# Gate stage of a layer kernel: two of its seven product banks are split so that six PSUM banks serve it instead of four

## The chip, the cores and the metric

The kernel runs on all 8 cores of one Trainium2 chip, one batch element on each core, with no exchange between the cores. The metric is the device time in microseconds (us) of the slowest core.

## The reference, cut to what matters

One layer: layer norm with modulation, linear attention, an MLP with GELU, and then a quantised gated MLP. The change lies in the last part.

```
gate = silu(_bitlinear(x, w_gate))          # [4096, 1024] x [1024, 4096] on each core
up   = _bitlinear(x, w_up)
out  = _bitlinear(gate * up, w_down)
# _bitlinear: x quantised to int8 levels by its row maximum, w to {-1, 0, 1}
```

## The kernel before, in words

The gated MLP runs over 4096 rows as NT = 32 tiles of 128 rows. The **gate stage** has a loop over i = 0..15 (two row tiles, one called XA, one XB) and inside it over j = 0..3 (512 + 512 columns of the hidden 4096); k = 4i + j numbers the 64 steps. In each step TensorE (`PE`) does two things:

- The gate product of a 2 x 2 block arrangement in Strassen-Winograd form, seven products of 4 matmuls each (`g_product`, line 1281, 128x128 by 128x512), in the order X<-A11, V<-S2, W<-S1, Z<-S3, X<-A12 (added to the first), V<-S4, Z<-A22. X, V, Z, W are the PSUM banks P4, P5, P0, P6. Each product steps the semaphore g_p.
- Four up products of 8 matmuls each (line 1332), U0 to U3, alternately into the banks P1 and P2. U0 and U1 use XA, U2 and U3 XB. Each waits (on f_p) for the reader of the product two before it.

So V and Z take two products in every step, and the second one waits for the reader of the first.

The readers, in the order in which their engines hold them:

- ScalarE (`ACT`): x_copy (X to gE, line 2380), w_copy (W to gF, 2386), silu11 (X to gS, 2392), silu_in on gK, gE and gF (2404), and between them quantisation of the previous tiles (`quant`, 2414), preparation of the next tiles (2316, 2327, 2345) and rounding of the down weights (2355, 2365).
- VectorE (`DVE`): e_sum (V + gE, 1951), h_sum (Z + gE to gH, 1959), c12_sum (V + gK to gK, 1965), c21_sum (Z + gH to gE, 1972). Each of these steps f_c by one, four for each k. After them p_block y = 0..3 (hidden block times up product, 1984) and p_max (1993). The order is written out by hand: at j = 1 the statistics of the next two tiles (y_stats, 1823 and 1824) stand between e_sum and h_sum; at j = 2 y_max (1847) stands between h_sum and c12_sum and waits for GpSimd (`POOL`, lines 961 and 963); at j = 3 p_block 1, p_max 1, p_scale and then x_sum (1876 to 1887) form S1 to S4 for the next i. TensorE's product V<-S2 at j = 0 waits for x_sum 1 (line 1880).
- POOL: gK = gF + gE (970), gF = gF + gH (976), and 961/963 for the next tiles.

After the last step comes the **down stage** (`product`, line 1339), which alternates between the bank sets (P4, P5, P0, P6) and (P1, P2, P3, P7). The gate stage itself writes neither P3 nor P7. P3 took the transposes that gave the first XA and XB ahead of it, and P7 took a part of the stages ahead.

Of the kernel before, what the change touches and what calls it, by code (L numbers as in the profile page):

```python
# [15 lines left out]
AF = mybir.ActivationFunctionType  # L16
ALU = mybir.AluOpType
# [11 lines left out]
def build_nc(ttot=TTOT):  # L29
# [22 lines left out]
    out = nc.dram_tensor("out", [ttot, D], F32, kind="ExternalOutput").ap()  # L52
# [79 lines left out]
    GB11, GB21, GB22, GT1, GT2, GT3, GT4 = range(7)  # L132
# [15 lines left out]
    gE = [at("gE%d" % b, 132 + 2 * b, [128, 512]) for b in range(2)]  # L148
    gF = at("gF", 136, [128, 512])
    gH = at("gH", 138, [128, 512])  # L150
    gK = at("gK", 140, [128, 512])
    gS = at("gS", 142, [128, 512])
# [61 lines left out]
    P = [psal("P%d" % i) for i in range(8)]  # L214
# [3 lines left out]
    PB = [P[4], P[5], P[6], P[0], P[1], P[2]]  # L218
    ORDER7 = (1, 6, 2, 5, 7, 3, 4)
    WB = [(P[4], P[5], P[0], P[6]), (P[1], P[2], P[3], P[7])]  # L220
    UB = [P[1], P[2]]


# [231 lines left out]
    NG = 2 * NT  # L455
# [14 lines left out]
    with nc.Block() as block:  # L470
# [546 lines left out]
        def _(t):  # L1017
# [115 lines left out]
            for c in range(NX):  # L1133
# [4 lines left out]
                for sl, kind in enumerate(slots(c)):  # L1138
# [24 lines left out]
                    elif kind == "v":  # L1163
# [3 lines left out]
                        j, hf = n // 2, n % 2  # L1167
# [111 lines left out]
            def g_product(bank, lhs, j, x, first=True):  # L1279
                for r in range(4):  # L1280
                    mm = t.matmul(out=bank[:], lhsT=lhs[:, r, :], rhs=G7[:, j, x, r, :],  # L1281
                                  start=(first and r == 0), stop=(r == 3),
                                  skip_group_check=not first)
                mm.then_inc(g_p, 1)

            X, V, Z, W = WB[0]
            for i in range(NT // 2):
                XA, XB2 = XAB[i % 2]
                S1, S2, S3, S4 = S4x[i % 2]
                A11, A12, A22 = XA[:, 0:4, :], XA[:, 4:8, :], XB2[:, 4:8, :]  # L1290
                for j in range(4):
                    k = 4 * i + j
                    if j == 0:
                        t.wait_ge(pev_out, 8 * NP + 2 * i + 2)
                    if i == 0:
                        t.wait_ge(w_in[j], 48)
                    if k > 0:
                        t.wait_ge(f_sg, 4 * k - 3)
                    g_product(X, A11, j, GB11)
                    if j == 0:  # L1300
                        t.wait_ge(s_s, 4 * i + 2)
                    if k > 0:
                        t.wait_ge(f_c, 4 * k - 1)
                    g_product(V, S2, j, GT2)
                    if k > 0:
                        t.wait_ge(f_e, 2 * k)
                    else:
                        t.wait_ge(pj_t, 4 * NP - 3)
                    g_product(W, S1, j, GT1)
                    if j == 0:  # L1310
                        t.wait_ge(s_s, 4 * i + 3)
                    if k > 0:
                        t.wait_ge(f_c, 4 * k)
                    else:
                        t.wait_ge(pj_t, 4 * NP - 2)
                    g_product(Z, S3, j, GT3)
                    t.wait_ge(f_e, 2 * k + 1)
                    g_product(X, A12, j, GB21, first=False)
                    if j == 0:
                        t.wait_ge(s_s, 4 * i + 4)  # L1320
                    t.wait_ge(f_c, 4 * k + 1)
                    g_product(V, S4, j, GB22)
                    t.wait_ge(f_c, 4 * k + 2)
                    g_product(Z, A22, j, GT4)
                    for y in range(4):
                        l = 4 * k + y
                        if l >= 2:
                            t.wait_ge(f_p, l - 1)
                        else:
                            t.wait_ge(pj_t, 4 * NP - 1 + l)  # L1330
                        for kc in range(KC):
                            mm = t.matmul(out=UB[l % 2][:], lhsT=(XA, XB2)[y // 2][:, kc, :],  # L1332
                                          rhs=Uw[:, 2 * j + y % 2, kc, :],
                                          start=(kc == 0), stop=(kc == KC - 1))
                        mm.then_inc(f_u, 1)
# [8 lines left out]
            for i in range(NT // 2):  # L1344
                b = i % 2
                A11, A12, S3, A22, S1, S2, S4 = Ap[b]
                X, V, Z, W = WB[b]
                t.wait_ge(a_un, 4 * i + 1)
                if i == 0:
                    t.wait_ge(w_in[0], 48 + 16)  # L1350
                    t.wait_ge(f_sg, 4 * NG - 3)
                elif i == 1:
                    t.wait_ge(f_p, 8 * NT)
                    t.wait_ge(pev_out, 8 * NP + NT)
                else:
                    t.wait_ge(f_y, 4 * (i - 2) + 1)
                product(X, A11, DB11)
                t.wait_ge(s_s, 2 * NT + 4 * i + 3)
                if i == 0:
                    t.wait_ge(w_in[1], 48 + 32)  # L1360
                    t.wait_ge(f_c, 4 * NG - 1)
                elif i >= 2:
                    t.wait_ge(f_c, 4 * NG + 3 * (i - 2) + 2)
                product(V, S2, DT2)
                t.wait_ge(f_e, 2 * NG + i + 1)
                t.wait_ge(a_un, 4 * i + 2)
                product(X, A12, DB21, first=False)
                if i == 0:
                    t.wait_ge(w_in[2], 48 + 32)
                    t.wait_ge(f_e, 2 * NG)  # L1370
                elif i >= 2:
                    t.wait_ge(f_c, 4 * NG + 3 * (i - 2) + 1)
                product(W, S1, DT1)
                if i == 0:
                    t.wait_ge(f_c, 4 * NG)
                elif i >= 2:
                    t.wait_ge(f_c, 4 * NG + 3 * (i - 2) + 3)
                product(Z, S3, DT3)
                if i == 0:
                    t.wait_ge(w_in[3], 48 + 32)  # L1380
                t.wait_ge(s_s, 2 * NT + 4 * i + 4)
                t.wait_ge(w_u, 3 * i + 1)
                product(V, S4, DB22)
                t.wait_ge(w_u, 3 * i + 3)
                t.wait_ge(a_un, 4 * i + 4)
                product(Z, A22, DT4)
# [3 lines left out]
        def _(v):  # L1390
# [557 lines left out]
            def e_sum(k):  # L1948
                v.wait_ge(g_p, 7 * k + 2)
                v.wait_ge(f_e, 2 * k + 1)  # L1950
                v.tensor_tensor(out=gE[k % 2][:], in0=WB[0][1][:], in1=gE[k % 2][:], op=ALU.add
                                ).then_inc(f_c, 1)

            def h_sum(k):
                v.wait_ge(g_p, 7 * k + 4)
                v.wait_ge(f_c, 4 * k + 1)
                if k > 0:
                    v.wait_ge(f_po, 2 * k)
                v.tensor_tensor(out=gH[:], in0=WB[0][2][:], in1=gE[k % 2][:], op=ALU.add
                                ).then_inc(f_c, 1)  # L1960

            def c12_sum(k):
                v.wait_ge(g_p, 7 * k + 6)
                v.wait_ge(f_po, 2 * k + 1)
                v.tensor_tensor(out=gK[:], in0=WB[0][1][:], in1=gK[:], op=ALU.add
                                ).then_inc(f_c, 1)

            def c21_sum(k):
                v.wait_ge(g_p, 7 * k + 7)
                v.wait_ge(f_c, 4 * k + 2)  # L1970
                v.wait_ge(f_po, 2 * k + 1)
                v.tensor_tensor(out=gE[k % 2][:], in0=WB[0][2][:], in1=gH[:], op=ALU.add
                                ).then_inc(f_c, 1)

            def p_block(k, y):
# [112 lines left out]
            for i in range(NT // 2):  # L2088
                k = 4 * i
# [84 lines left out]
        def _(a):  # L2174
# [199 lines left out]
            def x_copy(k):  # L2374
                a.wait_ge(g_p, 7 * k + 1)
                if k >= 2:
                    a.wait_ge(f_p, 4 * (k - 2) + 3)
                else:
                    a.wait_ge(pj_mm, 4 * NP)
                a.activation(out=gE[k % 2][:], in_=WB[0][0][:], func=AF.Identity).then_inc(f_e, 1)  # L2380

            def w_copy(k):
                a.wait_ge(g_p, 7 * k + 3)
                if k > 0:
                    a.wait_ge(f_p, 4 * k)
                a.activation(out=gF[:], in_=WB[0][3][:], func=AF.Identity).then_inc(f_e, 1)  # L2386

            def silu11(k):
                a.wait_ge(g_p, 7 * k + 5)
                if k > 0:  # L2390
                    a.wait_ge(f_p, 4 * k - 3)
                a.activation(out=gS[:], in_=WB[0][0][:], func=AF.Silu,
                             scale=gs[:, k // 4 * 2:k // 4 * 2 + 1]).then_inc(f_sg, 1)

            def silu_in(k, y):
# [51 lines left out]
            for i in range(NT // 2):  # L2447
# [4 lines left out]
                for j in range(4):  # L2452
                    k = 4 * i + j
# [99 lines left out]
```

## Time and profile before

| what | value |
|---|---|
| median of 3 runs | 2864.53 us |
| the three runs | 2864.53, 3078.21, 2855.36 us |
| the profiled execution | 2865.07 us |
| its span on the slowest core (core 3) | 2863.5 us |
| spans of the eight cores | 2842.4 to 2863.5 us |

The span is from the first to the last instruction of a core. 1.6 us of the profiled execution lie outside it. In rows, a duration of a matmul is modelled and longer than the distance between two matmuls; distances are read from the start times. L12 is line 12 of the kernel. "idle before <-X" is the time in which an engine sat idle and what ended it.

### The profile page before, as it was taken

How to read it: one execution, taken by the hardware profiler on the slowest of the kernel's cores; microseconds unless marked ns; L12 is line 12 of the kernel's file. 1: busy time of each engine (PE TensorE's matmuls, PEld its weight loads, DVE VectorE, ACT ScalarE, POOL GpSimd, SP SyncE). 2: the span in 40 equal slices, each digit the busy share in tenths (PEclk: the TensorE clock that was granted, in tenths of full speed). 3: DMA queues.
4: the chain of work that ended last, by engine and by line, in shares of the span. 5: the costliest groups of instructions: out<-in, count | busy, mean ns of one | idle time of the engine just before them, and what ended most of it. 6: DMA issues, size and time to landing. Idle time of an engine off the chain costs nothing.

```text
span 2863.5 us, 53148 instructions; the slowest of 8 cores (2842.4 to 2863.5 us)
## 1 busy us (share of the span) xinstructions
PE 2757.0 (96%) x16602; PEld 1551.7 (54%) x16602; DVE 1966.8 (69%) x3335; ACT 1361.2 (48%) x2285; POOL 515.4 (18%) x548
## 2 busy tenths in 40 slices
PE   5799999899899999999999999999999999999999
PEld 2466666556566667667666544444444444444444
DVE  3488888875566656567666477777777777666565
ACT  1556666564233233323333357777766555633331
POOL 1011111110000000000000245456454443100000
PEclk8999999999999999999999999999999999999999
DMA  9777777576766666466556613333321113645453
GB/s 229 144 182 180 184 184 181 136 158 176 254 190 185 188 200 192 140 177 203 173 165 182 249 56 100 97 118 96 100 87 40 49 52 89 166 127 130 130 133 92
DMA packets 433821, 423.41 MB, mean 148 GB/s; under 512 B 268932, under 2 KB 314116, under 8 KB 431752
## 3 DMA queue, kind: packets, MB, share of 16 engines
q1 hardware_dynamic: 423560, 394.84, 47.8%
q0 software_dynamic: 9984, 25.17, 5.5%
q8 instruction: 138, 2.26, 0.3%
q14 instruction: 139, 1.14, 0.2%
HBM read 303.77 MB, written 108.02 MB: 144 GB/s over the span
## 4 chain that ended last, share of the span: by engine, by line
PE 76%; DMA 8%; DVE 6%; issue 4%; ACT 3%; SPq 2%; DVEq 0%; POOL 0%; ACTq 0%; POOLq 0%
PE P L1332 14%; PE P L1339 14%; PE P L1128 12%; PE P L1224 11%; PE P L1281 11%; PE P L1158 5%; PE P L1110 3%; PE P L1169 2%; DMA prep<-dT 2%; DMA prep<-uT 2%; PE P L1070 2%; DMA Wq<-qT 1%; DMA wm<-wmod 1%; DMA gring<-wmod 1%; ACT Eb L2231 1%
## 5 line engine op out<-in xcount | busy, mean ns | idle before, releaser
L1224 PE MATMUL P<-PJ,hid 128*128 128x512 bf16 x2048 | 449.9, 379 | 1.3 <-ACT hid L2298 1.3
L2298 ACT ACTIVATE hid<-P,fcb_s 128x256 bf16<-128x256 f32 x512 | 214.8, 471 | 444.8 <-PE P L1128 444.8
L1339 PE MATMUL P<-D,Ap 128*128 128x512 fp8e4 x1792 | 387.0, 379 | 0.0
L1224 PEld LDWEIGHTS P<-PJ,hid 128*128 128x128 bf16 x2048 | 199.1, 98 | 234.7 <-issue 3.8
L1339 PEld LDWEIGHTS P<-D,Ap 128*128 128x128 f16 x1792 | 175.3, 98 | 211.6 <-issue 0.4
L874 POOL TENSOR_TENSOR va<-mv,epsc 128x1 f32<-128x1 f32 x96 | 29.3, 305 | 1361.1 <-DVE mv L1475 870.8
L1281 PE MATMUL P<-G,S 128*128 128x512 fp8e4 x1024 | 241.9, 379 | 5.8 <-DVE S L1880 5.8
L1128 PE MATMUL P<-xn2T,FCa 128*128 128x256 bf16 x2048 | 228.6, 274 | 8.4 <-DVE x2r L1797 7.9
L1332 PE MATMUL P<-Uw,XA 128*128 128x512 fp8e4 x1024 | 231.5, 379 | 0.0
L1332 PE MATMUL P<-Uw,XB 128*128 128x512 fp8e4 x1024 | 231.5, 379 | 0.0
L1128 PE MATMUL P<-xn2T,FCb 128*128 128x256 bf16 x2048 | 226.8, 273 | 0.0
L1128 PEld LDWEIGHTS P<-xn2T,FCa 128*128 128x128 bf16 x2048 | 200.7, 98 | 37.6 <-issue 10.4
L1128 PEld LDWEIGHTS P<-xn2T,FCb 128*128 128x128 bf16 x2048 | 200.2, 98 | 24.0 <-issue 0.9
L1993 DVE TENSOR_REDUCE pmx<-pbuf 128x1 f32<-128x512 f32 x256 | 175.2, 684 | 38.7 <-DVE pbuf L1984 37.2
L1763 DVE TENSOR_REDUCE psums<-prep 128x1 f32<-128x512 f32 x192 | 125.4, 681 | 107.3 <-DMA prep<-dT 38.4
L1281 PEld LDWEIGHTS P<-G,S 128*128 128x128 f16 x1024 | 99.2, 98 | 129.3 <-issue 11.7
L1332 PEld LDWEIGHTS P<-Uw,XB 128*128 128x128 f16 x1024 | 100.1, 98 | 121.0 <-issue 0.8
L1332 PEld LDWEIGHTS P<-Uw,XA 128*128 128x128 f16 x1024 | 100.2, 98 | 120.8
L2414 ACT ACTIVATE pqb<-pbuf,pfac 128x1024 int8<-128x1024 f32 x128 | 142.0, 1137 | 21.0 <-DVE pfac L2011 20.4
L970 POOL TENSOR_TENSOR gK<-gF,gE 128x512 f32<-128x512 f32 x64 | 81.2, 1269 | 372.3 <-ACT gF L2386 351.4
L1110 PE MATMUL P<-Wo,amid 128*128 128x512 bf16 x512 | 126.9, 394 | 15.8 <-DMA amid<-amidB 9.7
L1281 PE MATMUL P<-G,XA 128*128 128x512 fp8e4 x512 | 131.4, 379 | 0.0
(173 smaller groups left out, 4446.2 us busy)
## 6 DMA issues: line engine op xcount, KB each, us to landing
prep<-gT SPq DMA_DIRECT2D x128, 256.0 KB, 3.4
prep<-uT SPq DMA_DIRECT2D x128, 256.0 KB, 3.3
x1r<-scr_x SPq DMA_DIRECT2D x64, 512.0 KB, 4.2
xr<-x SPq DMA_DIRECT2D x32, 512.0 KB, 5.0
scr_x<-hb SPq DMA_DIRECT2D x32, 512.0 KB, 3.6
x2r<-scr_x SPq DMA_DIRECT2D x32, 512.0 KB, 6.3
xp<-x SPq DMA_DIRECT2D x32, 512.0 KB, 7.0
scr_x<-xp SPq DMA_DIRECT2D x32, 512.0 KB, 3.8
```

The lines of the kernel that those rows point to most:

```text
L970: g.tensor_tensor(out=gK[:], in0=gF[:], in1=gE[k % 2][:], op=ALU.add).then_inc(f_po, 1)
L1110: mm = t.matmul(out=bank[:], lhsT=amid[c % 2][:, kc, 128 * j:128 * (j + 1)], rhs=Wo[:, kc, 512 * hf:512 * (hf + 1)], start=(kc == 0), stop ...
L1128: mm = t.matmul(out=bank[:, CX * b:CX * b + CX], lhsT=Wt[:, kc, f0:f0 + 128], rhs=xt[:, kc, :], start=(kc == 0), stop=(kc == KC - 1))
L1158: mm = t.matmul(out=bank[:, CX * b:CX * b + CX], lhsT=Wt[:, kc, 128 * fb:128 * (fb + 1)], rhs=xt[:, kc, :], start=(kc == 0), stop=(kc == K ...
L1224: mm = t.matmul(out=bank[:], lhsT=hid[:, (kc + 16) % 32, 128 * j:128 * (j + 1)], rhs=PJ[:, kc, 512 * n:512 * (n + 1)], start=(kc == first) ...
L1281: mm = t.matmul(out=bank[:], lhsT=lhs[:, r, :], rhs=G7[:, j, x, r, :], start=(first and r == 0), stop=(r == 3), skip_group_check=not first)
L1332: mm = t.matmul(out=UB[l % 2][:], lhsT=(XA, XB2)[y // 2][:, kc, :], rhs=Uw[:, 2 * j + y % 2, kc, :], start=(kc == 0), stop=(kc == KC - 1))
L1339: mm = t.matmul(out=bank[:], lhsT=lhs[:, m, :], rhs=rhs[:, m, :], start=(first and m == 0), stop=(m == 15), skip_group_check=not first)
L1763: v.tensor_reduce(out=psums[:, 64 * w + b:64 * w + b + 1], in_=src[:], axis=AX, op=ALU.add, apply_absolute_value=True).then_inc(prep_used, 1)
L1993: v.tensor_reduce(out=pmx[y // 2][:, n:n + 1], in_=pb_[y // 2][:, 512 * n:512 * (n + 1)], axis=AX, op=ALU.max, apply_absolute_value=True). ...
L2298: a.activation(out=hid[:, (oc + 16) % 32, :], in_=bank[:, CX * b:CX * b + CX], func=AF.Gelu, bias=fcb[:, oc:oc + 1]).then_inc(gelu_out, 1)
L2414: a.activation(out=pqb[y][:, 1024 * q:1024 * (q + 1)], in_=pb_[y][:, 1024 * q:1024 * (q + 1)], func=AF.Identity, scale=pfac[y][:]).then_in ...
```

## The change

Two more names join the gate stage's banks: `GBK = (P4, P5, P0, P6, P3, P7)`, taken as X, V, Z, W, R, Q. The product of S4 goes to Q (P7) instead of V, and the product of A22 to R (P3) instead of Z. The order of the seven products, the order of all readers and every size stay. The waits of TensorE follow the new owners of the banks: for k > 0 the S4 product waits for c12_sum of the step before (f_c 4k - 1), and the A22 product for c21_sum of the step before (f_c 4k); until now they waited for e_sum and h_sum of the same step (4k + 1, 4k + 2). The S2 product now waits for e_sum of the step before (4k - 3) and the S3 product for h_sum of the step before (4k - 2), and the first down products for the same two of the last step. c12_sum and c21_sum read Q and R.

```
+    GBK = (P[4], P[5], P[0], P[6], P[3], P[7])
...
-            X, V, Z, W = WB[0]
+            X, V, Z, W, R, Q = GBK
...
                     if k > 0:
-                        t.wait_ge(f_c, 4 * k - 1)
+                        t.wait_ge(f_c, 4 * k - 3)
                     g_product(V, S2, j, GT2)
...
                     if k > 0:
-                        t.wait_ge(f_c, 4 * k)
+                        t.wait_ge(f_c, 4 * k - 2)
                     else:
                         t.wait_ge(pj_t, 4 * NP - 2)
                     g_product(Z, S3, j, GT3)
...
-                    t.wait_ge(f_c, 4 * k + 1)
-                    g_product(V, S4, j, GB22)
-                    t.wait_ge(f_c, 4 * k + 2)
-                    g_product(Z, A22, j, GT4)
+                    if k > 0:
+                        t.wait_ge(f_c, 4 * k - 1)
+                    g_product(Q, S4, j, GB22)
+                    if k > 0:
+                        t.wait_ge(f_c, 4 * k)
+                    g_product(R, A22, j, GT4)
...
-                    t.wait_ge(f_c, 4 * NG - 1)        # down stage, i == 0, ahead of V<-S2
+                    t.wait_ge(f_c, 4 * NG - 3)
...
-                    t.wait_ge(f_c, 4 * NG)            # down stage, i == 0, ahead of Z<-S3
+                    t.wait_ge(f_c, 4 * NG - 2)
...
             def c12_sum(k):
-                v.tensor_tensor(out=gK[:], in0=WB[0][1][:], in1=gK[:], op=ALU.add
+                v.tensor_tensor(out=gK[:], in0=GBK[5][:], in1=gK[:], op=ALU.add
...
             def c21_sum(k):
-                v.tensor_tensor(out=gE[k % 2][:], in0=WB[0][2][:], in1=gH[:], op=ALU.add
+                v.tensor_tensor(out=gE[k % 2][:], in0=GBK[4][:], in1=gH[:], op=ALU.add
```

The other edits rename `WB[0][n]` to `GBK[n]` for the same bank in e_sum, h_sum, x_copy, w_copy and silu11.

## Rows read from the trace of the kernel before

**Rows 1.** The page, busy time by engine: us, share of the span, instructions.

```profile
PE 2757.0 (96%) x16602; PEld 1551.7 (54%) x16602; DVE 1966.8 (69%) x3335; ACT 1361.2 (48%) x2285; POOL 515.4 (18%) x548
```

**Rows 2.** Waits of all engines, 1620 to 2465 us: total us, times, longest.

```profile
PE P L1281 <- DVE gH L1959: 8.6, 15, 0.9
...
PE P L1281 <- DVE S L1880: 5.8, 9, 0.8
...
DVE fm L1847 <- POOL x1r L963: 5.4, 8, 0.7
```

**Rows 3.** Timeline of PE, one undisturbed step: start us, us, what.

```profile
1703.22 1.03 PE L1281 MATMUL P<-G,XA 128*128 128x512 fp8e4 x4
...
1716.17 1.03 PE L1281 MATMUL P<-G,XA 128*128 128x512 fp8e4 x4
```

**Rows 4.** Timeline of PE around the A22 product of i = 2, j = 1.

```profile
1746.43 1.03 PE L1281 MATMUL P<-G,S 128*128 128x512 fp8e4 x4
1747.99 1.02 PE L1281 MATMUL P<-G,XB 128*128 128x512 fp8e4 x4 [0.53 <-DVE gH L1959]
```

**Rows 5.** Timeline of all engines, i = 2, end of j = 1 and j = 2.

```profile
1747.95 0.64 DVE L1965 TENSOR_TENSOR gK<-P,gK 128x512 f32<-128x512 f32 x1
...
1749.26 0.69 DVE L1972 TENSOR_TENSOR gE<-P,gH 128x512 f32<-128x512 f32 x1 [0.67 <-PE P L1281]
...
1750.04 0.72 ACT L2404 ACTIVATE gE<-gE,gs 128x512 f32<-128x512 f32 x1 [0.64 <-DVE gE L1972]
...
1757.89 0.57 ACT L2380 ACTIVATE gE<-P 128x512 f32<-128x512 f32 x1
...
1759.21 1.03 PE L1281 MATMUL P<-G,XA 128*128 128x512 fp8e4 x4
...
1760.99 1.22 DVE L1847 TENSOR_REDUCE fm<-x1r 128x1 f32<-128x1024 f32 x1 [0.68 <-POOL x1r L963]
...
1764.18 0.69 DVE L1984 TENSOR_TENSOR pbuf<-gS,P 128x512 f32<-128x512 f32 x1
...
1765.25 2.97 PE L1332 MATMUL P<-Uw,XB 128*128 128x512 fp8e4 x13
```

**Rows 6.** The same places of i = 7.

```profile
2015.33 1.02 PE L1281 MATMUL P<-G,XB 128*128 128x512 fp8e4 x4 [0.75 <-DVE gH L1959]
...
2031.87 0.69 DVE L1984 TENSOR_TENSOR pbuf<-gS,P 128x512 f32<-128x512 f32 x1
...
2032.70 1.67 PE L1332 MATMUL P<-Uw,XB 128*128 128x512 fp8e4 x7
```

**Rows 7.** Timeline from U2 of j = 3 to the S2 product of the next i.

```profile
1991.93 3.62 PE L1332 MATMUL P<-Uw,XB 128*128 128x512 fp8e4 x16
...
1992.27 0.69 DVE L1984 TENSOR_TENSOR pbuf<-gK,P 128x512 f32<-128x512 f32 x1 [0.18 <-PE P L1332]
...
1995.38 1.03 PE L1281 MATMUL P<-G,XA 128*128 128x512 fp8e4 x4
...
1995.77 1.13 DVE L1880 TENSOR_TENSOR S<-S,XA 128x512 f16<-128x512 f16 x1
...
1997.15 2.75 PE L1281 MATMUL P<-G,S 128*128 128x512 fp8e4 x12 [0.74 <-DVE S L1880]
```

**Rows 8.** Line 1339, the down stage: instructions, then idle time before them.

```profile
L1339 PE MATMUL P<-D,Ap x1792: 376/379/379, 2471.5 to 2858.2; 128*128 128x512 fp8e4 x200
...
  issue: 0.4, 1
```

**Rows 9.** Windows of core 3: length, busy by engine, granted clock, DMA.

```profile
564.00:568.00 4.00, 2.92 (x7) 1.05 (x8) 4.00 (x7) 0.72 (x2) 0.80 (x2) 0.50 0.41 135
...
1624.00:2472.00 848.00, 833.63 (x3845) 373.82 (x3844) 659.78 (x1283) 549.01 (x727) 393.31 (x312) 1.00 0.29 90
```

**Rows 10.** Timeline of PE in the first of these windows.

```profile
565.08 3.57 PE L1110 MATMUL P<-Wo,amid 128*128 128x512 bf16 x8 [6.07 <-DVE Vst L1527]
568.45 2.36 PE L1169 MATMUL P<-Wv,xnT 128*128 128x512 bf16 x8
```

More of the change, by code:

```diff
@@ L1950, in e_sum @@
                 v.wait_ge(f_e, 2 * k + 1)
-                v.tensor_tensor(out=gE[k % 2][:], in0=WB[0][1][:], in1=gE[k % 2][:], op=ALU.add
+                v.tensor_tensor(out=gE[k % 2][:], in0=GBK[1][:], in1=gE[k % 2][:], op=ALU.add
                                 ).then_inc(f_c, 1)
@@ L1958, in h_sum @@
                     v.wait_ge(f_po, 2 * k)
-                v.tensor_tensor(out=gH[:], in0=WB[0][2][:], in1=gE[k % 2][:], op=ALU.add
+                v.tensor_tensor(out=gH[:], in0=GBK[2][:], in1=gE[k % 2][:], op=ALU.add
                                 ).then_inc(f_c, 1)
@@ L2379, in x_copy @@
                     a.wait_ge(pj_mm, 4 * NP)
-                a.activation(out=gE[k % 2][:], in_=WB[0][0][:], func=AF.Identity).then_inc(f_e, 1)
+                a.activation(out=gE[k % 2][:], in_=GBK[0][:], func=AF.Identity).then_inc(f_e, 1)
             def w_copy(k):
@@ L2385, in w_copy @@
                     a.wait_ge(f_p, 4 * k)
-                a.activation(out=gF[:], in_=WB[0][3][:], func=AF.Identity).then_inc(f_e, 1)
+                a.activation(out=gF[:], in_=GBK[3][:], func=AF.Identity).then_inc(f_e, 1)
             def silu11(k):
@@ L2391, in silu11 @@
                     a.wait_ge(f_p, 4 * k - 3)
-                a.activation(out=gS[:], in_=WB[0][0][:], func=AF.Silu,
+                a.activation(out=gS[:], in_=GBK[0][:], func=AF.Silu,
                              scale=gs[:, k // 4 * 2:k // 4 * 2 + 1]).then_inc(f_sg, 1)
```

## The prediction, made before the changed kernel ran

> **What bounds the kernel now.** I read the page first: TensorE is busy 96% of the span, VectorE 69%, ScalarE 48% [rows 1]. So the kernel ends when TensorE has worked off its list, and a change that leaves the list alone can only gain what TensorE sits idle, in the stage it touches. The second view is therefore the list of waits, cut to the gate stage (1624 to 2472 us). TensorE has two entries in it: 15 waits for h_sum (gH, line 1959), 8.6 us in all, and 9 for x_sum (S, line 1880), 5.8 us [rows 2]. That is the whole prize. The same two totals stand in the waits of all eight cores, so what is gained here is gained on the slowest one too.
>
> A second route gives the same size. An undisturbed step runs from 1703.22 to 1716.17, 12.95 us for its 60 matmuls, 0.216 us each [rows 3]. The window of the stage, 848 us long, holds 3845 matmuls [rows 9]; at 0.2158 these make 829.9 us. 18.1 us are lost. How much is that of waits? Idle time is counted from the modelled end of a matmul, 1.03 us after the start of four, while the next could have started after 0.86. So each wait costs its idle time and 0.17 us: the A22 product starts 1.56 us after the S4 product, 0.70 later than it could, with 0.53 shown as idle [rows 4]. For h_sum this is 8.6 + 15 x 0.17 = 11.1 us; for x_sum 5.8 + 9 x 0.17 = 7.3 us. Together 18.4, as good as all of it.
>
> **The change part by part.**
>
> *A22 into its own bank.* All 15 waits for h_sum stand at j = 1 of i = 0 to 14, where y_stats comes between e_sum and h_sum on VectorE. The A22 product now waits for c21_sum of the step before, which ran at 1749.26 [rows 5], 11 us ahead of the next A22 product (one step of 12.95 after 1747.99). The 15 waits go: 11.1 us, if nothing else is late.
>
> *What is late next.* After A22 come U0 and U1, which need p_block of the previous step, long done. c21_sum sat 0.67 us waiting for the A22 product [rows 5]. It can now start as soon as c12_sum is through, which began at 1747.95 with 0.64: about 1748.60 in place of 1749.26, 0.66 earlier. c12_sum itself does not move, since h_sum, the two aggregates and c12_sum run back to back. silu on gE waited 0.64 for c21_sum and moves 0.64 to 0.66 with it [rows 5]. Behind it ScalarE works without a gap down to the normalisation of the next tiles (line 2316), which starts POOL's line 961, and POOL's line 963 behind it ends the 0.68 us that y_max waits at j = 2 [rows 5]. So this whole chain of helpers moves forward by 0.66 and TensorE by 0.70.
>
> *Two tight places on that chain.* First, x_copy of j = 2, which releases the A12 product: it ends at 1757.89 + 0.57 = 1758.46, and the A12 product starts at 1759.21 [rows 5]. Slack 0.75, after the change 0.71. It holds. Second, U2 of j = 2 waits for p_block 0 of its own step, which y_max has pushed back: p_block 0 ends at 1764.18 + 0.69 = 1764.87, U2 starts at 1765.25 [rows 5]. Slack 0.38, then 0.34. It holds too. At i = 7 it does not: p_block 0 ends at 2031.87 + 0.69 = 2032.56 and U2 starts at 2032.70, at once behind it, and there TensorE would move by 0.75 + 0.17 = 0.92, its helpers by 0.66, a difference of 0.26 [rows 6]. I take 0.3 us off for this one. Sum: 11.1 - 0.3 = 10.8 us.
>
> *S4 into its own bank.* TensorE shows no wait for e_sum (line 1951) [rows 2]. Gain 0. Its cover is the A12 product, 0.86 us, and if that had been thin the two waits would have come together anyway.
>
> *The waits of the S2 and S3 products, and those at the head of the down stage*, move to earlier events of the previous step. They show no wait before [rows 2, 8]. 0. Nothing new is queued behind a later event: every wait in the diff is on an event that comes earlier than the one it replaces, except the S4 and A22 products at k > 0, whose new events are of the step before.
>
> *The banks P3 and P7.* In the gate stage the trace doesn't show them. The nearest row is the down stage, where every second i runs on P1, P2, P3 and P7, with 0.379 us as median and longest, and 0.4 us of idle time in one place [rows 8]. So a write to them costs nothing more; bounds 0 and, if that 0.4 were all theirs, 0.4 us once. I take 0.
>
> *The waits for x_sum stay.* They are tied to TensorE itself: p_block 1 of j = 3 waits for U1 (0.18 idle), which ends where U2 begins, 1991.93; then p_max, p_scale and x_sum 1 start at 1995.77, and the S2 product starts at 1997.15 where 1995.38 + 0.86 = 1996.24 was possible [rows 7]. If TensorE comes earlier, all of this comes earlier. Bounds: 0 and 7.3 us gained; I take 0, by this chain.
>
> By the profiled execution: 2865.1 - 10.8 = 2854.3 us, with a span of 2863.5 - 10.8 = 2852.7. The median of the runs shown (2864.5) is 0.5 under the profiled time. Forecast **2853.7 us**, 0.4% faster. A measurement of this kernel can tell about 2% from no change, so this is no change by that measure.
>
> A rule speaks against this. The stage's waits are removed by giving a product a second bank, and the trace says that they are waits for a bank's reader [rows 4]. The Trainium skill (TensorE: Matmul & The Clock Gate, "HAM oscillation — how this bites in real kernels") reports a kernel in which added PSUM double-buffering gave no further gain, 126.6 against 125.5 us. By that rule the time would stay at 2864.5, which is the first rival's upper end; the kernel there waited on something else than its banks, here the row names the bank's reader.
>
> **The rivals.**
>
> *1. The wait only moves.* If the helpers did not move with TensorE, the 0.70 gained at j = 1 would meet p_block 0 at U2 of j = 2 with 0.38 of slack: 0.32 us and more given back in each of the steps where y_max is late. Its wait for POOL stands 8 times in the list of waits, 5.4 us [rows 2], so 8 x 0.32 = 2.6 us, which gives 2856.3. If x_copy and the S2 product were late as well, up to all 10.8 would go, 2864.5. For it: ScalarE has no gap between 1750 and 1758. Against it: the chain starts at c21_sum, which waits for TensorE by name [rows 5].
>
> *2. The x_sum waits shrink too*, because VectorE at the end of i has less to catch up: 10.8 + 7.3 = 18.1 us, 2846.4. Against it: the 0.18 us of waiting for U1 in rows 7 shows VectorE even with TensorE there.
>
> *3. Slower: the clock falls in the gate stage.* Price: at a granted clock of 0.50 (1.2 GHz) eight matmuls with 512 columns took 568.45 - 565.08 = 3.37 us, 0.421 each in place of 0.216 [rows 9, 10]; TensorE had been idle for 6.07 us before. Each us spent so loses about half a us. 22 us of it would eat the gain, 136 us (2 x (57.3 + 10.8)) would make the kernel 2% slower. If a tenth of the stage fell so, 85 us, the loss would be 42 us less the 10.8 gained: 2896. Against it: the stage is granted 1.00 through all its 848 us, with its waits no longer than 0.9 us [rows 2, 9].
>
> By a rule of the Trainium skill (same page, "A second HAM failure mode: psum-queue depth-cycling") a kernel that cycled through PSUM banks had its clock go back and forth; six banks in place of four would then be worse and rival 3 would hold. The trace speaks against it, since the stage cycles through four gate banks and two up banks now at 1.00 [rows 9].
>
> *4. The change does not take hold*: the events of the step before turn out late, and the wait for h_sum is replaced by one for c21_sum. Then 2864.5. The distance of 10 us between them makes this improbable.
>
> **How the numbers follow.** Forecast (15 waits gone, x_sum's stay, 2852 to 2856): 0.78. Rival 1: 0.12, rival 2: 0.05, rival 3: 0.03, rival 4: 0.02. Two of the runs shown and the profiled one go from 2855.4 to 2865.1, so the measured level itself is open by some 9 us: from the lowest, 2855.4 - 10.8 = 2844.6; rival 2 gives 2846.4. For the low end 2842. The high end takes in rivals 1 and 4 at 2864.5 to 2865.1: 2866. Faster by over 2% needs 57 us where 18.4 are idle: 0.01. Slower by over 2%: rival 3 in its strong form, with what the third run's 3078 leaves open: 0.03. Within 2%: 0.96.
>
> **What the profile after would show.** No entry "DVE gH L1959" (or its new line) among TensorE's waits; the A22 product 0.86 us after the S4 product at every j = 1; c21_sum at j = 1 straight behind c12_sum, without the 0.67 us of waiting for TensorE; the x_sum waits unchanged at 9 times and 5.8 us; U2 at j = 2 of i = 7 some 0.3 us late behind p_block (gS), and nowhere else by more than 0.1; the stage 10.8 us shorter; granted clock 1.00 in it. I would be wrong if a new entry "DVE pbuf" or "ACT gE" of over 2 us appeared among TensorE's waits, if the S entry changed by over 2 us, or if the stage's clock fell.

## The result, and the profile after

| | before | after |
|---|---|---|
| median of 12 runs each | 2864.72 us | 2851.32 us |
| lowest run | 2855.36 us | 2845.57 us |
| profiled execution, its longest span | 2865.07, 2863.5 us | 2848.30, 2846.8 us |
| gate stage, first gate product to first down product | 847.4 us | 836.4 us |

The ratio is 0.996 with a 95% interval of 0.9949 to 0.9971, a gain of 8.3 to 14.6 us on 2864.72. The forecast 10.8 lies in it. The gain is larger than the comparison is uncertain, and far inside the 2% within which the kernels count as the same. Each list of twelve holds three runs of over 2890 us, in a slower state of the chip, which the ratio leaves out.

The stage's length is the sharpest measure here, as it leaves out what varies ahead of the stage. It is read from two rows of a kernel: the first start of the gate product of A11 (first matmul, XA) and the first start of the down product. Before, 1624.1 to 2471.5 us. After, from the lists of instructions of lines 1282 and 1342 (us: first and last start at the end):

```profile
L1282 PE MATMUL P<-G,XA x512: 379/379/379, 1618.2 to 2445.8; 128*128 128x512 fp8e4 x171
L1342 PE MATMUL P<-D,Ap x1792: 376/379/379, 2454.6 to 2841.4; 128*128 128x512 fp8e4 x200
```

2454.6 - 1618.2 = 836.4, 11.0 us less. This holds on every core: in the two profiled executions the stage takes 847.4 us on all eight cores before and 836.4 to 836.5 after. The list of waits in the stage, which had 15 for gH and 9 for S [rows 2], has for TensorE, from 1600 us on:

```profile
PE P L1282 <- DVE S L1883: 5.7, 9, 0.8
PE P L1207 <- ACT xq L2330: 1.1, 1, 1.1
```

The second lies ahead of the stage. The 15 waits for h_sum are gone and none came in their place in this list; the 9 for x_sum are as they were. The window of the stage shows the granted clock at 1.00 (the number ahead of the last two), as before [rows 9]:

```profile
1618.00:2455.00 837.00, 831.18 (x3844) 374.89 (x3843) 659.38 (x1283) 547.72 (x727) 393.32 (x312) 1.00 0.29 91
```

Next the timeline of all engines at the end of j = 1, i = 6, the counterpart of [rows 4, 5], which show i = 2:

```profile
1949.95 1.03 PE L1282 MATMUL P<-G,S 128*128 128x512 fp8e4 x4
...
1950.77 0.67 DVE L1962 TENSOR_TENSOR gH<-P,gE 128x512 f32<-128x512 f32 x1
1950.81 1.03 PE L1282 MATMUL P<-G,XB 128*128 128x512 fp8e4 x4
...
1951.55 0.64 DVE L1968 TENSOR_TENSOR gK<-P,gK 128x512 f32<-128x512 f32 x1
...
1952.11 0.68 DVE L1975 TENSOR_TENSOR gE<-P,gH 128x512 f32<-128x512 f32 x1
...
1952.91 0.71 ACT L2407 ACTIVATE gE<-gE,gs 128x512 f32<-128x512 f32 x1
```

The A22 product (XB) starts 0.86 us after the S4 product where it took 1.56, while h_sum is only beginning. c21_sum starts 0.56 after c12_sum where it was 1.31, without its 0.67 of waiting for TensorE, and silu on gE without waiting for it. So TensorE's start has moved, and with it that of the helpers.

### The profile page after: what moved, and what is told of

It reads as the page before. It is cut to its first block, busy times and chain, and to the rows that moved or that the text cites. A ratio compares the mean times of both kernels' runs of the same rounds, so it can differ in the third digit from the quotient of the medians.

```text
span 2846.8 us, 53146 instructions; the slowest of 8 cores (2837.0 to 2846.8 us)
## 1 busy us (share of the span) xinstructions
PE 2754.7 (97%) x16602; PEld 1553.3 (55%) x16602; DVE 1968.4 (69%) x3335; ACT 1360.0 (48%) x2285; POOL 515.1 (18%) x548
## 4 chain that ended last, share of the span: by engine, by line
PE 86%; DMA 4%; ACT 3%; DVE 3%; issue 2%; SPq 1%; POOL 0%; DVEq 0%; ACTq 0%; POOLq 0%
PE P L1129 15%; PE P L1335 15%; PE P L1225 14%; PE P L1342 14%; PE P L1282 13%; PE P L1159 5%; PE P L1111 3%; PE P L1170 2%; PE P L1071 1%; DMA Wq<-qT 1%; DMA wm<-wmod 1%; ACT Eb L2234 1%; PE P L1033 1%; DMA gring<-wmod 1%; DMA amid<-amidB 1%
```

## The experiments

All ratios are to the kernel before, run on the same chip; "stage" is read as above. Each wait in the list costs TensorE its idle time and 0.17 us, since idle time is counted from the modelled end of a matmul (1.03 us after the start of four, where 0.86 would do); the expectations call these 0.17 us restart. Where the text says "by start times", it is the distance between the starts of two matmuls less 0.216 us, which also shows delays too short for the list.

| run | stage us | TensorE's waits in the stage: us, times | ratio, interval |
|---|---|---|---|
| before | 847.4 | gH 8.6, 15; S 5.8, 9 | |
| the change | 836.4 | S 5.7, 9 | 0.9960 (0.9949 to 0.9971) |
| A22 bank only | 836.6 | S 5.8, 9 | 0.9961 (0.9949 to 0.9973) |
| S4 bank only | 847.4 | gH 8.6, 15; S 5.8, 9 | 0.9996 (0.9982 to 1.0010) |
| six banks, waits back | 847.4 | gH 8.6, 15; S 5.8, 9 | 1.0002 (0.9991 to 1.0012) |
| x_sum early | 834.9 | pbuf 4.4, 8 | 0.9970 (0.9957 to 0.9982) |
| h_sum first, four banks | 846.2 | S 5.8, 9; gE 5.6, 8; pbuf 1.8, 8 | 0.9993 (0.9983 to 1.0004) |
| x_sum early, four banks | 847.3 | gH 14.6, 22 | 1.0008 (0.9995 to 1.0021) |
| x_sum early, p_scale later | 834.0 | pbuf 1.6, 7; gE 0.4, 1 | 0.9957 (0.9938 to 0.9976) |
| the same, y_max later | 847.4 | pbuf 13.3, 16; gE 0.6, 2 | 0.9992 (0.9979 to 1.0005) |
| the change again | 836.5 | S 5.7, 9 | 0.9958 (0.9942 to 0.9974) |

**Which half of the change works.** Run e1_a22_only:

```
-                    if k > 0:
-                        t.wait_ge(f_c, 4 * k - 1)
-                    g_product(Q, S4, j, GB22)
+                    t.wait_ge(f_c, 4 * k + 1)
+                    g_product(V, S4, j, GB22)
```

c12_sum reads V again, and the S2 product of the next step, in the down stage too, waits for it (f_c 4k - 1).

> Only the A22 product gets a bank of its own (P3); the S4 product goes back to V and waits for e_sum of its own step. If the whole gain is the wait for h_sum: gate stage 836.5 us as in the changed kernel (847.4 before), ratio to before 0.996, no entry for gE (e_sum) among TensorE's waits. If the S4 bank has a part in it: a wait for e_sum appears, the stage lies between 837 and 847 us.

Measured: 836.6 us, 0.9961, no wait for e_sum. Run e2_s4_only, the other half:

```
-                    if k > 0:
-                        t.wait_ge(f_c, 4 * k)
-                    g_product(R, A22, j, GT4)
+                    t.wait_ge(f_c, 4 * k + 2)
+                    g_product(Z, A22, j, GT4)
```

c21_sum reads Z again, and the S3 product of the next step, in the down stage too, waits for it (f_c 4k).

> Only the S4 product gets a bank of its own (P7); the A22 product goes back to Z and waits for h_sum of its own step. If the whole gain is the wait for h_sum: stage 847.4 us, 15 waits of 8.6 us for gH as before, ratio 1.000. If merely spreading the products over more banks helps: stage under 845 us, ratio 0.998 or less.

Measured: 847.4 us, and the waits of before:

```profile
PE P L1282 <- DVE gH L1961: 8.6, 15, 0.9
PE P L1282 <- DVE S L1882: 5.8, 9, 0.8
```

The bank of A22 carries the gain, the bank of S4 nothing.

**The bank or the wait?** Run e3_waits_back keeps all six banks and restores the waits:

```
-                    if k > 0:
-                        t.wait_ge(f_c, 4 * k - 1)
+                    t.wait_ge(f_c, 4 * k + 1)
                     g_product(Q, S4, j, GB22)
-                    if k > 0:
-                        t.wait_ge(f_c, 4 * k)
+                    t.wait_ge(f_c, 4 * k + 2)
                     g_product(R, A22, j, GT4)
```

> All six banks as in the changed kernel, but the S4 and A22 products wait again for e_sum and h_sum of their own step, although they no longer need to. If the wait is the cause and the banks are nothing in themselves: 847.4 us and the 15 waits of 8.6 us back, ratio 1.000. If the banks P3 and P7 help or cost in themselves, it differs from before by that: under 845 or over 850 us.

Measured: 2469.9 - 1622.5 = 847.4 us, ratio 1.0002. Writing to P3 and P7 costs and gives nothing. Both waits came back here, but the wait for e_sum alone cost nothing in e1_a22_only, so the wait for h_sum is all.

**Could VectorE's order have done it without a bank?** Run e5_hsum_first, from the kernel before:

```
                 e_sum(k + 1)
+                h_sum(k + 1)
                 if more:
                     y_stats(ta)
                     y_stats(tb)
-                h_sum(k + 1)
-                if more:
```

> The kernel before with its four banks, and on VectorE at j = 1 h_sum ahead of y_stats instead of behind it. If the 15 waits were only VectorE's order: all of them go without a new bank. But c12_sum and c21_sum then stand behind y_stats, some 0.5 us later than in the changed kernel, so ScalarE and GpSimd do not move forward with TensorE; by the slack of 0.38 us read at U2 of j = 2 a wait for p_block (pbuf) of about 0.3 us appears in up to 9 steps: stage 839 to 840 us (836.4 in the changed kernel, 847.4 before), ratio 0.997. If the helpers' chain does not matter: 836.4 us.

Measured: 846.2 us. The 15 waits are gone, and nearly all they were worth has come back as others, more than I expected. The list of TensorE's waits:

```profile
PE P L1281 <- DVE S L1880: 5.8, 9, 0.8
PE P L1281 <- ACT gE L2379: 5.6, 8, 0.9
PE P L1332 <- DVE pbuf L1984: 1.8, 8, 0.5
```

The sum closes with 0.17 us more for each: 5.6 + 1.8 + 16 x 0.17 = 10.1 back, of 11.1 gained. The line for pbuf had been foreseen, the line for gE (x_copy) not: it stands at the place whose slack the prediction read as 0.75 us, x_copy ahead of the A12 product at j = 2. The timeline of i = 6, j = 1 and 2:

```profile
1960.78 0.69 DVE L1959 TENSOR_TENSOR gH<-P,gE 128x512 f32<-128x512 f32 x1 [1.02 <-PE P L1281]
...
1962.10 1.03 PE L1281 MATMUL P<-G,XB 128*128 128x512 fp8e4 x4
...
1964.19 0.69 DVE L1965 TENSOR_TENSOR gK<-P,gK 128x512 f32<-128x512 f32 x1
...
1965.61 0.71 ACT L2403 ACTIVATE gE<-gE,gs 128x512 f32<-128x512 f32 x1
...
1973.44 0.58 ACT L2379 ACTIVATE gE<-P 128x512 f32<-128x512 f32 x1
...
1974.12 0.69 DVE L1951 TENSOR_TENSOR gE<-P,gE 128x512 f32<-128x512 f32 x1 [2.36 <-ACT gE L2379]
...
1974.16 1.02 PE L1281 MATMUL P<-G,XA 128*128 128x512 fp8e4 x4 [0.67 <-ACT gE L2379]
...
1975.02 1.03 PE L1281 MATMUL P<-G,S 128*128 128x512 fp8e4 x4
```

Measured from the start of the A22 product, silu on gE starts 1965.61 - 1962.10 = 3.51 us later here, 2.10 later in the changed kernel (1950.81, 1952.91) and 2.05 before (1747.99, 1750.04; rows 4, 5). From silu on gE to x_copy ScalarE needs the same time in both, 7.83 us here and 7.85 before. So the helpers are 3.51 - 2.05 = 1.46 us behind where they were, measured against TensorE. TensorE loses 0.67 + 0.17 = 0.84 us here, so the room that it had was 0.62 and not 0.75. The missing 0.14 is the time from the end of x_copy (1973.44 + 0.58 = 1974.02) to the start of the product that it releases (1974.16). It belongs to every slack that is read from an end to a start. The second place closes in the same way: 1.46 - 0.84 = 0.62 reach U2, whose slack of 0.38 is 0.24 by this count, and 0.38 should be lost; the list has 0.18 + 0.17 = 0.35 at this step. Why 1.46? VectorE now sits idle for 1.02 us until the Z product ends, time that y_stats used to fill. Another 0.24 comes from the aggregates, which now stand directly behind the last y_stats: c12_sum starts 0.42 us after their start (1963.77, 1964.19), against 0.18 in the changed kernel (1951.37, 1951.55). The order costs VectorE what the bank does not: with the bank, y_stats stays in that gap. I had put this at 0.5 us.

**Can the other waits go as well?** Run e4_xsum_early, from the changed kernel:

```
                     p_max(k + 3, y)
-                p_scale(2 * i)
                 if more:
                     x_sum(i + 1, 0)
                     x_sum(i + 1, 1)
-                    p_block(k + 3, 2)
+                p_scale(2 * i)
+                if more:
                     x_sum(i + 1, 2)
+                    p_block(k + 3, 2)
                     x_sum(i + 1, 3)
```

> The changed kernel, and on VectorE at j = 3 the order x_sum 0, x_sum 1, p_scale, x_sum 2, p_block 2, x_sum 3 in place of p_scale, x_sum 0, x_sum 1, p_block 2, x_sum 2, x_sum 3. If the waits for x_sum hang on p_scale ahead of them (1.3 us against waits of 0.9): all 9 go, stage 836.5 - 7.3 = 829.2 us, ratio to before 0.9935. If the later p_scale holds up the quantisation and with it x_copy on ScalarE: a wait for gE (x_copy) of 0.2 to 0.7 us each takes their place, stage 832 to 837 us.

Measured: 834.9 us. All 9 waits for S went (7.2 us), and 8 waits for p_block gave 5.8 back (4.4 + 8 x 0.17), seven at U2 of j = 0 and one at U2 of j = 2 in i = 7. The stage lies in the range that I had named for new waits, but they stand at another place than x_copy. Timeline of i = 6, j = 0:

```profile
1949.61 0.69 DVE L1968 TENSOR_TENSOR gK<-P,gK 128x512 f32<-128x512 f32 x1 [0.54 <-POOL gK L971]
...
1950.82 0.15 DVE L2003 TENSOR_REDUCE pM<-pmx 128x1 f32<-128x8 f32 x1
...
1951.97 0.69 DVE L1987 TENSOR_TENSOR pbuf<-gS,P 128x512 f32<-128x512 f32 x1
...
1952.81 3.61 PE L1335 MATMUL P<-Uw,XB 128*128 128x512 fp8e4 x16 [0.54 <-DVE pbuf L1987]
```

Between c12_sum and p_block 0, on which U2 waits, stand c21_sum and the second p_scale, which takes 1951.97 - 1950.82 = 1.15 us. TensorE arrives 0.9 us earlier than in the changed kernel, by the wait for x_sum that it no longer has, and the p_scale is in the way; run e7_pscale_later below tests this. The ratio of 0.9970 cannot show the 1.5 us of stage gained; its interval overlaps that of the change.

Run e6_xsum_early_old_banks makes the same edit to the kernel before:

> The kernel before with its four banks and the x_sum order of the run e4. If the two kinds of waits are independent: the 15 waits for gH stay at 8.6 us, the 9 for S go, the 8 for pbuf at U2 of j = 0 come (4.4 us), stage 847.4 - 1.5 = 845.9 us, ratio 0.9995. If the second bank is what made room for it: the gH waits grow and the stage is at or over 847.4 us.

Measured: 847.3 us; the waits of TensorE in the stage:

```profile
PE P L1281 <- DVE gH L1959: 14.6, 22, 1.0
```

The S waits are gone, and seven new waits for h_sum have come at j = 0, 0.68 us each. Those at j = 1 of the same i grew from 0.53 to 0.73. By start times the A22 product loses 12.3 us at j = 1 (11.1 before) and 6.0 at j = 0. So the two kinds are not independent: with four banks h_sum is the next thing late, and this edit cannot have the 7.3 us of the x_sum waits. The second bank made room for part of them.

Run e7_pscale_later adds to e4_xsum_early, with six banks, at j = 0:

```
                 c21_sum(k)
+                p_block(k, 0)
                 if i > 0:
                     p_scale(2 * i - 1)
-                for y in range(2):
-                    p_block(k, y)
-                    p_max(k, y)
+                p_max(k, 0)
+                p_block(k, 1)
+                p_max(k, 1)
```

> The run e4 and in addition, on VectorE at j = 0, p_block 0 ahead of the second p_scale (1.15 us) instead of behind it. If that p_scale is what makes U2 late: the 8 waits for pbuf (4.4 us and 8 x 0.17 of restart) go, stage 834.9 - 5.8 = 829.1 us, which is 64 steps of 12.95 us, ratio to before 0.9935. If it is the late x_sum and w_copy chain: part of them stays, stage 831 to 834 us.

Measured: 2457.8 - 1623.8 = 834.0 us, 4.9 more than with all waits gone and at the end of the range named for the other case. The waits at U2 of j = 0 went; these took their place:

```profile
PE P L1335 <- DVE pbuf L1987: 1.6, 7, 0.5
...
PE P L1282 <- ACT gE L2385: 0.4, 1, 0.4
```

Six of the seven stand at U2 of j = 2, the second tight place of the prediction, and one at U3 of j = 0. The rest of the loss is in delays too short for the list, as at the A12 product of i = 6, j = 2:

```profile
1963.92 2.75 PE L1282 MATMUL P<-G,S 128*128 128x512 fp8e4 x12
...
1966.07 0.58 ACT L2385 ACTIVATE gE<-P 128x512 f32<-128x512 f32 x1
...
1966.79 1.02 PE L1282 MATMUL P<-G,XA 128*128 128x512 fp8e4 x4
```

It starts 2.87 us after the start of the S2, S1 and S3 products, whose 12 matmuls take 2.59, and again 0.14 behind the end of x_copy (1966.65). By start times, over the whole stage: U2 at j = 2 loses 2.5 us in six steps, the A12 product at j = 2 1.7 in six, U3 at j = 0 1.0 in seven, U3 at j = 1 0.1 in one. These 5.3 us are the stage less 64 undisturbed steps of 12.95 us (834.0 - 828.8 = 5.2). So both tight places of the prediction hold TensorE here. Why the helpers come later no run separates. The ratio, 0.9957, cannot be told from the 0.9960 of the change: this is the shortest stage of all, and a better kernel by the stage alone.

Run e8_ymax_later adds to e7_pscale_later and went after those waits, at j = 2:

```
-                if more:
-                    y_max(ta)
                 c12_sum(k + 2)
                 c21_sum(k + 2)
+                p_block(k + 2, 0)
                 if more:
+                    y_max(ta)
                     y_factors(ta)
-                for y in range(4):
+                p_max(k + 2, 0)
+                for y in range(1, 4):
```

> The run e7 and in addition, on VectorE at j = 2, y_max and y_factors of the first tile behind p_block 0 instead of ahead of c12_sum, so that VectorE no longer waits for GpSimd ahead of the product that releases U2. If that wait is what makes U2 late in the 7 remaining steps (1.6 us idle, 2.8 us with restarts): stage 834.0 - 2.8 = 831.2 us, ratio to before 0.9943. If the later y_factors delays the xq of the next tile on ScalarE instead: new waits for x_copy (gE) or S, stage 832 to 836 us.

Measured: 2472.1 - 1624.7 = 847.4 us, all gain gone. The timeline of i = 6, j = 2:

```profile
1975.00 1.27 POOL L971 TENSOR_TENSOR gK<-gF,gE 128x512 f32<-128x512 f32 x1
...
1976.37 0.69 DVE L1968 TENSOR_TENSOR gK<-P,gK 128x512 f32<-128x512 f32 x1 [2.01 <-POOL gK L971]
...
1977.58 0.68 DVE L1987 TENSOR_TENSOR pbuf<-gS,P 128x512 f32<-128x512 f32 x1
1978.17 1.21 DVE L1850 TENSOR_REDUCE fm<-x1r 128x1 f32<-128x1024 f32 x1
...
1980.86 0.68 DVE L1987 TENSOR_TENSOR pbuf<-gK,P 128x512 f32<-128x512 f32 x1
1981.69 1.89 PE L1335 MATMUL P<-Uw,XB 128*128 128x512 fp8e4 x8 [0.91 <-DVE pbuf L1987]
```

c12_sum needs GpSimd's gK, which is queued behind the same x1r product that y_max waited for. So y_max had stood in time that VectorE would have been idle anyway (2.01 us now), and behind p_block 0 it delays p_block 1, on which U3 waits: TensorE idles 0.71 to 1.17 us at U3 of j = 2 in each i but the last, 15.6 us by start times. The mistake is that of e5_hsum_first once more: work that fills an idle gap was moved out of it.

Run e9_change_again, the changed kernel beside it on the same chip:

> The changed kernel unaltered, beside e8 on the same chip: stage 836.4 us, ratio to before 0.996. If e8 is better in time and not only in its stage, the two ratios differ by 0.0018.

Measured: 2456.6 - 1620.1 = 836.5 us and 0.9958. The first measurement holds.

## Why the prediction was right

*The prize.* 15 waits worth 11.1 us with their restarts. The stage with A22's bank alone is 836.6 us and with the waits put back 847.4, a difference of 10.8; the changed kernel itself has 836.4, 11.0 less. This was shown by the runs in both directions.

*What is late next.* The whole chain of helpers was to move by 0.66 us. c21_sum follows c12_sum directly, and silu on gE starts 2.10 us after the A22 product in place of 2.05: it has moved with TensorE. x_copy at j = 2 was to keep a slack of 0.71: in i = 6, start and duration are

```profile
1960.74 0.57 ACT L2383 ACTIVATE gE<-P 128x512 f32<-128x512 f32 x1
...
1962.04 1.03 PE L1282 MATMUL P<-G,XA 128*128 128x512 fp8e4 x4
```

1962.04 - 1961.31 = 0.73 us. The slack was there, but smaller than read: 0.14 of it is the time between the two that e5_hsum_first showed, so 0.61 before and 0.59 after could be used, and 0.24 in place of 0.38 at U2. Both places held in every i but 7.

U2 at j = 2 of i = 7 was to cost 0.3 us. The timeline before, then that of the changed kernel:

```profile
2029.14 3.62 PE L1332 MATMUL P<-Uw,XA 128*128 128x512 fp8e4 x16
...
2032.70 1.67 PE L1332 MATMUL P<-Uw,XB 128*128 128x512 fp8e4 x7
```

```profile
2017.33 3.62 PE L1335 MATMUL P<-Uw,XA 128*128 128x512 fp8e4 x16
...
2020.21 0.69 DVE L1987 TENSOR_TENSOR pbuf<-gS,P 128x512 f32<-128x512 f32 x1
...
2021.04 2.32 PE L1335 MATMUL P<-Uw,XB 128*128 128x512 fp8e4 x10
```

16 matmuls take 3.45, so U2 loses 3.71 - 3.45 = 0.26 us, about what the prediction had. That it agrees is in part luck: the kernel before had already lost 3.56 - 3.45 = 0.11 us at this place, so the change cost 0.15 and not 0.3. The prediction took TensorE's 0.92 from i = 7 but the helpers' 0.66 from i = 2; at i = 7 the helpers moved by 0.92 - 0.15 = 0.77.

*S4's bank at 0, the banks P3 and P7 at 0.* Shown by e2_s4_only (847.4 us) and e3_waits_back (847.4 us). The prediction gave the cover of the S4 product as one product and did not measure the margin to e_sum. It became thin in e5_hsum_first, at j = 2: e_sum ends at 1974.12 + 0.69 = 1974.81, and the S4 product starts at 1975.02, 0.86 after the A12 product and so not late. x_copy had held both back, as the prediction said.

*The waits for x_sum stay.* 5.7 us, 9 times, as forecast. By start times the S2 product at j = 0 loses 7.5 us before and after, in 14 steps, five of them by 0.05 us only. Run e4_xsum_early shows that p_scale ahead of x_sum was a part of the chain. Rival 2 is out. The clock stayed at 1.00, so rival 3 is out, and c21_sum of the step before never shows as a wait, so rival 4 is out.

*Rival 1, the wait only moves*, did not happen in the change, and happened nearly in full where the helpers came later (e5_hsum_first, 10.1 of 11.1 us). U2, priced with 2.6 us, cost 1.8 + 8 x 0.17 = 3.2, and x_copy, named only in passing, 5.6 + 8 x 0.17 = 7.0. But that run is harsher than the rival: there the helpers fell 1.46 us behind TensorE, where the rival has 0.70. With the slacks of 0.61 and 0.24, the rival as stated would have cost about 8 x (0.70 - 0.24) = 3.7 us, an estimate from these rows, in place of 2.6. No run shows it at that size.

The Trainium skill (TensorE: Matmul & The Clock Gate, "HAM oscillation — how this bites in real kernels") reports no further gain from double-buffering. This does not carry over: here a second bank gave 11.0 us. Of the two second banks one did it all and one nothing; the report fits the one whose product had no wait for its reader in the list. That the kernel of the report waited on something else than its banks was my inference.

The Trainium skill (same page, "A second HAM failure mode: psum-queue depth-cycling") describes a kernel that cycled through PSUM banks and whose clock went back and forth. The trace here does not agree: eight banks serve the stage at a granted clock of 1.00, in a window of 837 us.

*The measured time* moved by some 11.5 us by the ratio (0.4% of 2864.72) and the stage by 11.0; the medians by 13.4. The interval holds all three. What is beyond the stage does not come from it: in the two profiled executions all that follows the stage takes 392.0 to 392.2 us on every core, before and after. Only the stage's start differs between cores and executions, and the edit changes nothing ahead of it. So the 2.4 us between the forecast of 2853.7 and the measured 2851.32 test nothing, and it is the stage that tests the mechanism.

## What to carry to other kernels

A wait for a bank is worth its idle time plus what the modelled end of a matmul hides, here 0.17 us each, and here only the product whose wait is in the list needed the bank. Before moving a helper's work out of the critical place, ask what it fills: work that stands in a gap of its own engine is free there; taken out, it leaves the gap behind and lands later, ahead of something that TensorE waits for. And follow the chain one lap: the slack at the next two places (0.75 and 0.38 us, less 0.14 each for the time from a helper's end to TensorE's start) said more about what an edit would give than the wait that it removed.

## What was not expected of the hardware

The start of the gate stage lies anywhere between 1618.2 and 1633.6 us on the slowest cores in the profiled executions of kernels whose code is the same up to there, up to 15 us, more than the change is worth. Between the eight cores of the one profiled execution before it lies between 1602.9 and 1624.1 us. The stage itself repeats to 0.2 us (847.4 in the kernels before, e2_s4_only and e3_waits_back; 836.4, 836.5 and 836.6 in the change, its repetition and e1_a22_only). For an edit in a stage, the stage's own length in one trace told more than the median of twelve runs.
